# Routed tiles of a mixture of experts: rows fetched by transposing DMAs instead of transposed on TensorE

**Profiler page.** One profiled execution on the slowest core, in us unless ns is written; L12 is line 12 of the kernel. 1 busy time (PEld: TensorE's weight loads), 2 busy tenths in 40 slices (PEclk: granted clock), 3 DMA queues, 4 the chain that ended last, 5 costly groups with the idle time before them and its releaser, 6 DMA issues.

```text
span 783.0 us, 19326 instructions
## 1 busy us (share of the span) xinstructions
PE 653.2 (83%) x6980; PEld 570.4 (73%) x6980; DVE 624.0 (80%) x1171; ACT 456.3 (58%) x880; POOL 486.7 (62%) x378
## 2 busy tenths in 40 slices
PE   2868999935689885299999999749999999999992
PEld 2655776724477664189999999649899998999982
DVE  3769898963867843698788888998899999999984
ACT  0124544411134321188888888628888888888880
POOL 0222333320375754688888878956888888888883
PEclk9898999986799965599999999879999999999996
DMA  8613354444074221211244444314444434222221
GB/s 300 227 40 107 109 176 143 145 138 141 11 201 133 52 57 52 64 35 38 64 119 129 125 122 129 85 32 112 125 122 133 127 94 109 61 54 61 63 64 49
DMA packets 108322, 81.20 MB, mean 104 GB/s; under 512 B 20231, under 2 KB 103495, under 8 KB 107975
## 3 DMA queue, kind: packets, MB, share of 16 engines
q1 hardware_dynamic: 87751, 63.28, 26.8%
q0 software_dynamic: 20480, 16.68, 8.8%
HBM read 42.30 MB, written 37.36 MB: 102 GB/s over the span
## 4 chain that ended last, share of the span: by engine, by line
POOL 37%; PE 22%; DVE 16%; issue 14%; DMA 7%; SPq 2%; ACT 1%; DVEq 0%; POOLq 0%; ACTq 0%
POOL x_slots L437 19%; POOL w L446 16%; PE y_ps L508 3%; DVE flow L919 3%; DMA flow<-in_x 3%; DVE flow L911 2%; SPq L336 2%; DVE st L883 2%; PE pre_ps L528 2%; PE y_ps L631 2%; PE y_ps L633 2%; PE y_ps L632 2%; PE pre_ps L619 2%; PE pre_ps L617 2%; PE pre_ps L618 2%
## 5 line engine op out<-in xcount | busy, mean ns | idle before, releaser
L778 ACT ACTIVATE flow<-pre_ps,b,down 128x256 f32<-128x256 f32 (+1 forms) x576 | 276.8, 561 | 47.6 <-PE pre_ps L619 23.7
L446 POOL DMA_INDIRECT w<-y_slots,pos x128 | 200.6, 1567 | 51.6 <-issue 38.7
L631 PE MATMUL y_ps<-whi,flow 128*128 (+1 forms) x1152 | 208.1, 223 | 17.6 <-DVE flow L1063 11.9
L437 POOL DMA_INDIRECT x_slots<-w,pos x128 | 186.7, 1458 | 43.3 <-issue 43.3
L632 PE MATMUL y_ps<-wlo,flow 128*128 (+1 forms) x1152 | 206.6, 222 | 0.0
L633 PE MATMUL y_ps<-whi,flow 128*128 (+1 forms) x1152 | 206.4, 222 | 0.0
L1063 DVE SCALAR_TENSOR_TENSOR flow<-flow,up 128x1024 f16<-128x1024 f32 (+1 forms) x144 | 182.2, 1265 | 0.4
L1056 DVE TENSOR_SCALAR flow<-flow,up 128x1024 f16<-128x1024 f32 (+1 forms) x144 | 138.2, 960 | 43.4 <-ACT flow L778 28.8
L631 PEld LDWEIGHTS y_ps<-whi,flow 128*128 128x128 f16 (+1 forms) x1152 | 134.7, 117 | 28.0 <-DVE h_all L1070 13.3
L632 PEld LDWEIGHTS y_ps<-wlo,flow 128*128 128x128 f16 (+1 forms) x1152 | 134.8, 117 | 0.9
L633 PEld LDWEIGHTS y_ps<-whi,flow 128*128 128x128 f16 (+1 forms) x1152 | 134.9, 117 | 0.0
(11 more groups left out here) (128 smaller groups left out, 1151.8 us busy)
## 6 DMA issues: line engine op xcount, KB each, us to landing
flow<-in_x SPq DMA_DIRECT2D x16, 750.0 KB, 5.7
x_slots<-zeros SPq DMA_DIRECT2D x40, 256.0 KB, 4.2
xr_in<-x_slots SPq DMA_DIRECT2D x80, 128.0 KB
y_slots<-flow SPq DMA_DIRECT2D x80, 128.0 KB
w<-in_rw SPq DMA_DIRECT2D x2, 2048.0 KB, 8.7
x_tok<-xsplit SPq DMA_DIRECT2D x16, 250.0 KB
out<-h_all SPq DMA_DIRECT2D x16, 250.0 KB
w<-x_tok SPq DMA_DIRECT2D x10, 250.0 KB
```

The lines of the kernel that those rows point to most:

```text
L437: nc.gpsimd.indirect_dma_start(x_slots[h], bass.IndirectOffsetOnAxis(ap=pos[0:T, b, k:k + 1], axis=0), rows_all[0:T, b, :], None).then_inc ...
L446: nc.gpsimd.indirect_dma_start(gat[0:T, g % GBUF, b, k, :], None, y_slots[h], bass.IndirectOffsetOnAxis(ap=pos[0:T, g * GROUP + b, k:k + 1 ...
L631: nc.tensor.matmul(dsts[t], h, hi, start=first and f == 0, stop=False)
L778: last = nc.scalar.activation(gel[:, par, f * TILE:f * TILE + n], pre_ps[:, par, f // 2, (f % 2) * TILE:(f % 2) * TILE + n], ACT.Gelu, bia ...
```

**Old kernel.**

- median of three runs: 783.96 us (782.44 to 785.65)
- profiled execution: 784.87 us, span 783.0 us
- TensorE busy: 653.2 us (83%)
- VectorE busy: 624.0 us (80%)
- GpSimd busy: 486.7 us (62%)
- ScalarE busy: 456.3 us (58%)
- granted TensorE clock, mean: 0.915
- DMA: 81.20 MB, mean 104 GB/s
- scatters L437: 128, 186.7 us on GpSimd
- gathers L446: 128, 200.6 us on GpSimd
- copy to `xr_t` L792: 80, 47.7 us on ScalarE

**Task.**

```python
# token projection + causal softplus attention, two residual steps, then the FFN:
b, s, d = x.shape                      # 64, 125, 128
t = x.reshape(-1, d)                   # 8000 tokens
hs = gelu(einsum('td,nfd->ntf', t, sw1) + sb1[:, None, :], approximate=False)   # NS = 2 shared experts
shared = einsum('ntf,ndf->td', hs, sw2) + sb2.sum(axis=0)
probs = softmax(t @ gate_w.T + gate_b, axis=-1)                                  # E = 8
top_v, top_i = top_k(probs, 2)
cw = zeros_like(probs).at[arange(T)[:, None], top_i].add(top_v)
hr = gelu(einsum('td,efd->etf', t, rw1) + rb1[:, None, :], approximate=False)    # F = 512
oe = einsum('etf,edf->etd', hr, rw2) + rb2[:, None, :]
routed = einsum('etd,te->td', oe, cw)
return (shared + routed).reshape(b, s, d)
```

**Patch.** A tile's rows go from `x_slots` by two transposing DMAs, one for the high and one for the low half, straight into `xr_t`, which now has four buffers (two pairs). TensorE's transposes, ScalarE's copy and the buffer `xr_in` are gone. The load of tile n waits for the first products of tile n - 2 instead of for the transposes of tile n - 1.

```diff
--- before.py
+++ after.py
@@ -186,8 +186,7 @@
                     .rearrange("p (b f n) -> p b f n", b=2, f=FC) for n in range(2))
         o += 2 * FC * TILE
         y_out = flow[:, o:o + 2 * SUB * D].rearrange("p (b s n) -> p b s n", b=2, s=SUB)
-        xr_t = sb("xr_t", [P, 2, 2, TILE], F16)
-        xr_in = sb("xr_in", [P, 2, SUB, 2 * D], F16)
+        xr_t = sb("xr_t", [P, 2, 2, 2, TILE], F16)
 
         s_first, s_setup = sem("first_setup_loaded"), sem("setup_loaded")
         s_bias_chain, s_bias = sem("bias_chain"), sem("bias_parts_done")
@@ -218,9 +217,7 @@
         s_chosen = sem("experts_chosen")
         s_rows = [sem(f"part{h}_rows_loaded") for h in range(2)]
         s_scat = [sem(f"part{h}_scattered") for h in range(2)]
-        s_xr = [sem(f"tile_loaded{p}") for p in range(2)]
-        s_xp = [sem(f"tile_transposed{p}") for p in range(2)]
-        s_xrt = [sem(f"tile_t_stored{p}") for p in range(2)]
+        s_xrt = [[sem(f"tile_t_loaded{2 * k + p}") for p in range(2)] for k in range(2)]
         s_pre = [sem(f"pre_half{p}") for p in range(2)]
         s_gelu, s_hhi, s_hlo = sem("gelu_done"), sem("hidden_high"), sem("hidden_low")
         s_last_high = sem("shared_last_high")
@@ -366,15 +363,17 @@
 
             def slot_rows(slots, n, par):
                 h = 0 if n * 2 < PART_TILES[0] else 1
-                return slots[h][bass.ds((n * 2 + par - h * PART_TILES[0]) * TILE, TILE), :].rearrange("(s p) n -> p s n", p=P)
+                return slots[h][bass.ds((n * 2 + par - h * PART_TILES[0]) * TILE, TILE), :]
 
             def load_tile(n, par):
-                done(eng, s_xp[par], n)
-                eng.dma_start(xr_in[:, par], slot_rows(x_slots, n, par)).then_inc(s_xr[par], 16)
+                if n >= 2:
+                    eng.wait_ge(s_pre[1], (SJA + n - 2) * 2 + par + 1)
+                for h in range(2):
+                    eng.dma_start(xr_t[:, n % 2, par, h], slot_rows(x_slots, n, par)[:, h * D:(h + 1) * D], transpose=True).then_inc(s_xrt[n % 2][par], 16)
 
             def store_tile(n, par):
                 done(eng, s_yr[par], n + 1)
-                eng.dma_start(slot_rows(y_slots, n, par), y_out[:, par]).then_inc(s_yst[par], 16)
+                eng.dma_start(slot_rows(y_slots, n, par).rearrange("(s p) n -> p s n", p=P), y_out[:, par]).then_inc(s_yst[par], 16)
 
             wait_scattered(0)
             for n in range(NTILES // 2 + 3):
@@ -633,24 +632,13 @@
                         last = nc.tensor.matmul(dsts[t], l, hi, start=False, stop=final and f == FC - 1)
                 last.then_inc(s_y_mm, 1)
 
-            xp_h = [xp_ps[:, p, :].bitcast(F16) for p in range(2)]
-
-            def transpose_tile(n, par):
-                done(eng, s_xrt[par], n)
-                done(eng, s_xr[par], n + 1, 16)
-                for h in range(2):
-                    for s in range(SUB):
-                        c = h * TILE + s * P
-                        last = nc.tensor.transpose(xp_h[par][:, c:c + P], xr_in[:, par, s, h * D:(h + 1) * D], identh[:])
-                last.then_inc(s_xp[par], 1)
-
             def up_step(u, kind, n, par, expert):
                 if kind == "shared":
                     cols = bass.ds(n * 2 * T, 2 * T)
                     unit_up(u, par, xt_all[:, 0, cols], xt_all[:, 1, cols], 2 * T, (E + par) * F)
                 if kind == "routed":
-                    done(eng, s_xrt[par], n + 1)
-                    unit_up(u, par, xr_t[:, par, 0], xr_t[:, par, 1], TILE, expert * F)
+                    done(eng, s_xrt[n % 2][par], n // 2 + 1, 32)
+                    unit_up(u, par, xr_t[:, n % 2, par, 0], xr_t[:, n % 2, par, 1], TILE, expert * F)
 
             def addresses(kind, k, expert):
 
@@ -685,8 +673,6 @@
                 for par in range(2):
                     addresses(kind0, 1, experts[par])
                     down_step(p * 2 + par, kind0, n0, par, experts[par])
-                    if kind2 == "routed":
-                        transpose_tile(n2, par)
                     if par == 0:
                         addresses(kind1, 0, experts[2])
                         up_step(p * 2 + 3, kind1, n1, 1, experts[2])
@@ -786,12 +772,6 @@
                 nc.scalar.activation(hhi[:, par, FC - 1, 0:2 * T], gel4[:, par, FC - 1, 0:2 * T], ACT.Copy,
                                      scale=up[:, 1:2]).then_inc(s_last_high, 1)
 
-            def xr_out(u, n, par):
-                done(eng, s_pre[1], u - 1)
-                done(eng, s_xp[par], n + 1)
-                nc.scalar.activation(xr_t[:, par].rearrange("p h n -> p (h n)"),
-                                     xp_ps[:, par, :].bitcast(F16)[:, 0:2 * TILE], ACT.Copy).then_inc(s_xrt[par], 1)
-
             def act_step(p, pair):
                 (kind0, _), (kind1, n1), (kind2, n2) = pair(0), pair(1), pair(2)
                 experts = [0] * 2
@@ -800,8 +780,6 @@
                 if "routed" in (kind1, kind2):
                     experts = experts_of(mybir.EngineType.Activation, n1 - 1 if kind1 == "routed" else n2 - 2, 2, 4)
                 for par in range(2):
-                    if kind2 == "routed":
-                        xr_out(p * 2 + 4 + par, n2, par)
                     kind, u = (kind1, p * 2 + 3) if par == 0 else (kind2, p * 2 + 4)
                     if kind == "shared":
                         gelu(u, 1 - par, 2 * T, (E + 1 - par) * FC)
```

**Predicted.** It took TensorE to bound the routed stage and GpSimd's scatters, additions and gathers to set the end; gains of about 2, 0.9 and 1 to 2 us sum to about 4.5, so 784.0 - 4.5 = 779.5 us, range 773 to 802.

**After the run.** The kernel now needs 3.1% more time.

The kernel after takes 810.35 us (median of 4 runs, 806.41 to 811.15), against 784.81 us before: a ratio of 1.0312, 95% interval 1.0262 to 1.0362. The profiled execution took 806.41 us, with a span of 804.5 us. The forecast was 779.5 us.

What follows compares the result with a forecast made beforehand.

Steps and rivals of the forecast that it cites:

- the term for the transposing loads: Routed stage: transposing transfers must bring four halves of 64 KB per pair, with about 9 us of lead; no row prices them.
- the sum of 4.5 us of gain: Whole kernel: about 2 us from scatters, 0.9 us before the first gather, 1 to 2 us at the end.
- TensorE's share of the prediction: Routed stage: removing TensorE's four transposes per tile, 0.22 us, saves 0.44 us a pair, 17.6 us over 40 pairs.
- mostly off the path to the end: Most of the 17.6 us saved is hidden: part 0 waits for GpSimd's scatters, part 1's 8.8 us hide behind its gathers.
- The term of 2 us: Part 1's scatters on GpSimd: VectorE is quieter while TensorE waits about 8 us longer, so they end perhaps 2 us earlier.
- 0.9 us before the first gather: Two pairs lie between the additions and GpSimd's first gather; their shortening gains 0.9 us.
- 1 to 2 us at the end: End of the kernel: some 8 us of gathers run beside an idle VectorE, worth 1 to 2 us.
- The slower route: Routed stage: transposing transfers through one queue take 7 us a pair, not 5.74; about 824 us; slower by over 0.5%: chance 0.29.
- 20 pairs x 1.25 us = 25 us for part 0: Part 0, if transposing transfers take 7 us a pair instead of 5.74: a loss of 25 us.
- 25 us less 10 of slack for part 1: Part 1, at 7 us a pair: the same 25 us loss, less some 10 us of slack before the gathers need it.

**Why the prediction was wrong.**

The main cause of the outcome is the sync engine's queue. The prediction had seen that the transposing transfers must keep up with TensorE and gave that route 7 us a pair and 824 us, but as the less likely case, because no row priced them. Measured, a pair took 6.99 us, and the kernel 810.35 instead of 784.81 us. A transposing DMA of 64 KB holds the queue about 1.2 us, at times more (two in a row 2.43 us, in about every third case 3.3 to 3.9), where a plain load of a whole tile of 128 KB held it 0.36 us. With a mean of 1.40 us for a transposing issue and 0.58 us for a store, four and two of them fill the 6.99 us. VectorE then waits for the late stores (29.9 us from 400 to 495 us), TensorE behind it, and GpSimd's first gather comes 17.4 us later. Three runs show it: with the stores alone issued from another engine's queue the kernel took 790.36 us; the same move in the kernel before gave 786.29 us, nothing; and plain loads cut into nine pieces a pair, with no transposing transfer at all, took 819.35 us and 7.07 us a pair. The rival that a store just stands badly placed behind its loads fell: with four output buffers instead of two the time was 803.93 us.

The step that failed is the term for the transposing loads: the sum of 4.5 us of gain had none, so it put them at nothing, with no reason but a lead of about 9 us over their use. Instead they took a pair to 6.99 us and the kernel 25.5 us above the time before. A lead covers how long a transfer takes, not how many an issuing engine gets through. The page before had hinted at the direction: its two loads and two stores a pair used 4 x 0.36 = 1.4 of 5.74 us, and the change traded two loads for four transfers of a new kind. At 1.2 us for each, four loads and two stores at 0.36 us are 5.5 us, so a full queue was close; the price itself was in no row.

TensorE's share of the prediction held. The four transposes were put at 0.44 us a pair, and with the stores moved away a pair took 5.3 us instead of 5.74 us in the stretch from 479 to 505 us, where the loads came in time. Whether this saving is mostly off the path to the end, as the prediction said, stays open. With the stores moved away the kernel was no faster than before (790.36 against 786.29 us with the same stores moved), but there the four loads of a pair still held their queue 5.72 us in part 0, so the saving could hardly show. No run has the change with a queue that isn't full.

The term of 2 us, for GpSimd's scatters ending earlier beside a quieter VectorE, is not borne out. In the kernel after, the scatters did end 6 us earlier (494.77 against 500.75), but nothing was ready to use it. Nor does that show the effect of a quieter VectorE: the scatters of part 1 began 2.1 us earlier to start with (377.03 against 379.15), and in the kernel before with only the stores moved, where a pair still took 5.75 us, they ended as early (495.05). With the stores moved away in the kernel after and tiles of 2.65 us, the scatters fell into step with VectorE, one per 2.65 us instead of one per 1.91, and ended at 511.68, 10.9 us later than before. A faster TensorE may thus lose there what it saves; this is read from the trace, not isolated by a run. The two smaller terms, 0.9 us before the first gather and 1 to 2 us at the end, can't be judged, since the slow part 0 hides them.

The slower route's sum, 824 us, was right in its mechanism, one queue at 7 us a pair, and too large in its parts. It put 20 pairs x 1.25 us = 25 us for part 0 (the first half of the batches); the first gather came 17.4 us later (550.58 against 533.15). In the trace the additions, which hold VectorE for some 20 us in both kernels, began 6 us sooner; how the difference of 7.6 us is made up was not taken apart. It put 25 us less 10 of slack for part 1; from the first gather to the last it was 243.7 us instead of 238.1, only 5.5 us more, although GpSimd waited 13.50 us in between. Its gathers of part 0's rows were quicker: the first 64 took 112.3 us instead of 120.1 from first to last. VectorE was less busy then (60.95 instead of 74.17 us from 560 to 640 us); that this is the reason was not tested.

The Trainium skill, "Advanced Engine Details and Errata", section X-Bar Transpose (TRN2), says that transposing DMAs are as fast as regular ones. The traces here differ. With the stores moved to another queue in both kernels, 2.30 MB of transposing loads kept the DMA engines busy 23.1% of 50 us, and 2.32 MB of plain loads 16.1%. At the issuing queue the difference is larger: 1.2 us for 64 KB against 0.36 us for 128 KB. The Trainium skill, "DMA: Bandwidth & Descriptors", section Issuing engines are not separate DMA queues, says that issuing from several engines saves only the sequencer's time to initiate a DMA, usually small beside the DMA itself. The first half agrees with the traces: a pair got 1.16 us shorter with the stores moved, and its two store issues had taken 0.58 us each. Small it was not here: 20.0 us of the kernel's time, since the issuing queue was the limit.

**What to carry to other kernels.**

Before loads are cut up or changed in kind, add up how long each issue holds its queue in one period of the pipeline, the stores in the same queue too, and compare the sum with the period; more buffers didn't cure a full queue here (803.93 us with four output buffers instead of two). The mark of it in a profile is a loop in which no compute engine is full, the DMA engines are busy less than half of the time (0.47 here), and the queue's issues follow one another within 0.05 us, while an engine waits for a store. And when another engine's indirect transfers lie on the path, look at their pace as well: here GpSimd's scatters went from one per 1.91 us to one per 2.65 us while they ran in step with VectorE. When a queue has been relieved, look whether it is still full before the run is read as the change without its limit.

**What was not expected of the hardware.**

A plain issue took 0.36 us when the queue had been free, and 0.58 us right behind another. Both kinds of issue took 1 us or more longer at times: two transposing ones 2.43 or 3.70 us, five plain pieces 2.68 or 4.08 us; what makes the difference stays open. A transposing issue (median 1.242 us, 160 of them from 1.117 to 2.628) is two to three and a half times as long as a plain one. The transposing transfers also weigh on plain ones beside them: 2.23 MB of stores took 25.6% of the DMA engines' time in 50 us where the same stores took 15.7% beside plain loads. GpSimd's indirect scatters ran in step with VectorE at 2.65 us for ten in a row, and one of VectorE's instructions (L1041) stood at 20.05 us instead of 1.28 while GpSimd did its sixteen additions.
